# A four-layer conditional kernel: both chunks of a batch pair first, layer-0 adapters ahead of w1, the convolution band on GpSimd, group-two x1 in one go

## The chip, the cores and the metric

The kernel runs on one core of a Trainium2 chip. The metric is the time of one execution on the device in microseconds (us), the median of several runs. A trace of one execution, taken by the hardware profiler, stands beside it; it has its own time and, inside it, a span from the first to the last instruction.

## The reference

The input x has 8 batches of 128 tokens with 512 features, in fp32. Four layers are added to it one after the other:

```python
x = x + L0(x)   # x @ W0.T + bias0 + (x @ A0[id0[b]].T) @ B0[id0[b]].T      rank 16
x = x + L1(x)   # x @ W1[id1[b]].T                                            one of 16 weights for each batch
x = x + L2(x)   # x * sigmoid(conv5(mean of the first length[b] features))    one gate for each token
x = x + L3(x)   # x @ W3.T + bias3 + scale * (x @ A3[id3[b]].T) @ B3[id3[b]].T
```

The convolution has 5 taps and runs over the 128 tokens of a batch. The mean is masked by position < length[b].

## The kernel before

Each fp32 operand of a product is split in two: a high part, rounded to the type that TensorE multiplies at full rate (fp32r), written by ScalarE (the functions named raise), and the low part, the remainder, written by VectorE (the functions named lower). A product is then three matmuls: hi by hi, hi by lo and lo by hi. GpSimd adds the identity to the raw weights before they are split, so that x + L(x) is one product.

Layer 0 is computed transposed, for two groups of four batches. The first group goes chunk by chunk (a chunk is 128 of the 512 input features) into four PSUM banks, in the order in which x and w0 arrive: chunk 0 and chunk 1 in halves of two batches (a pair), chunks 2 and 3 whole. The second group goes by output columns (`layer0_column`, `oc` 0 to 3). `low_rank0` and `add_low_rank0` are the adapters, h0 the product between their two factors. x1T is the result of layer 0 with its bias; group two of it is `x1T(1, oc)`. Layer 1 then takes one batch at a time (`layer1(b)`); x2 is its result, copied out by ScalarE (`copy_x2`), summed under the mask by VectorE (`sum_x2`) and transposed by TensorE (`transpose_x2`), which runs inside `layer1(b + 1)`. ScalarE and VectorE split the transposed x2 (`raise_x2T`, `lower_x2T`), and `layer3(b)` starts when `x2T_hi` is there. The masked sums become gates by a matmul against `band`, a 128 by 128 matrix with the five taps on its diagonals (`convolve`, inside `layer3`). h3 is for layer 3 what h0 is for layer 0. From then on TensorE alternates `layer3(b)` and `layer1(b + 2)`.

Each engine runs its own list in the written order; a wait on a semaphore holds up all that is behind it on that engine. The raw buffers are shared: the third weight of layer 1, w1 of batch 2, lies in `x_raw`, the fourth in `w0_raw`; raw adapters of layer 0 lie in `w3_raw`, `x_raw` and `w0_raw`. All large loads are issued by SP in one list, and the small ones of ids by ScalarE, of taps, lengths and bias0 by GpSimd.

Lines of the profile that matter: L443 is the subtraction of VectorE for every low part, L510 the masked sum, L535 a step of the band, L234 and L261 GpSimd's additions of the identity, L242, L248 and L250 GpSimd's split of the layer-3 adapter factor (`split_a3`), L255 its low part of the other factor, L327 ScalarE's raise of w1, L358 that of x1T, L370 the copy of x2, L376 the raise of x2T. On TensorE L634 to L663 are chunks 0 and 1, L670 chunk 2, L708 the end of the adapters of layer 0, L724 to L729 layer 1, L740 the transposes, L760 to L770 layer 3.

## Time and profile before

| | |
|---|---|
| median of 3 runs | 98.24 us (98.17 to 99.07) |
| the profiled execution | 98.18 us, of it span 96.4 us |
| TensorE (PE) matmuls busy | 90.0 us, 93% of the span |
| VectorE (DVE) busy | 71.1 us, 74% |
| ScalarE (ACT) busy | 54.5 us, 57% |
| GpSimd (POOL) busy | 53.5 us, 56% |
| mean granted TensorE clock | 0.991 |
| read from HBM | 17.58 MB |

Rows of the timeline have the start in us, then the length in us, the engine (PEld is its weight load, SPq and the like a queue), the line, the operation, the output and inputs by their names without buffer numbers, the shape, and a count where several alike are merged; the length of a merged row runs from the first start to the last end. In brackets stands how long the engine was idle before, and what ended it. Lengths of matmuls overlap, since the engine is pipelined, so their pace is read from start to start.

### The profile page before, as it was taken

To read this page: it belongs to the slowest core of one execution; us is meant where nothing else is said; L and a number is where in the kernel's file an instruction comes from. 1 tells how busy PE (TensorE), PEld (TensorE's weight loads), DVE (VectorE), ACT (ScalarE), POOL (GpSimd) and SP (SyncE) were. 2 spreads that over 40 slices of the span, in tenths; PEclk is the share of its full clock that TensorE was granted. 3 is DMA by queue.
4 is the path that set the end of the run, shared out by engine and by line. 5 is a ranking of instruction groups with operands and counts; after the bars stand their busy time and mean duration, and the time that the engine had idled before them with its cause. 6 is when DMAs were issued, how large, how long until landed. Compare 5 with 4: busy or idle time off the path is not lost. (4 is left out here: it accounts for less than half of the span.)

```text
span 96.4 us, 1712 instructions
## 1 busy us (share of the span) xinstructions
PE 90.0 (93%) x529; PEld 75.6 (78%) x529; DVE 71.1 (74%) x122; ACT 54.5 (57%) x100; POOL 53.5 (56%) x66
## 2 busy tenths in 40 slices
PE   5995999999999999899999999999998999999950
PEld 4794978888888888688888888888886888888820
DVE  0434969996999939999996966999389998534430
ACT  6112769805999974948667458541786643244200
POOL 2021491070288989328999963702699999705000
PEclk9999999999999999999999999999999999999996
DMA  1969999999960698993007830079998042200203
GB/s 43 232 184 402 389 399 401 260 388 399 391 228 10 156 336 225 417 401 132 7 19 211 314 130 0 24 202 308 383 333 319 0 138 94 109 7 0 109 0 109
DMA packets 8942, 19.78 MB, mean 205 GB/s; under 512 B 998, under 2 KB 2534, under 8 KB 8934
## 3 DMA queue, kind: packets, MB, share of 16 engines
q1 hardware_dynamic: 8688, 19.54, 57.9%
q0 software_dynamic: 96, 0.01, 1.0%
q10 hardware_dynamic: 150, 0.13, 0.4%
q8 instruction: 4, 0.07, 0.3%
q14 instruction: 4, 0.03, 0.1%
HBM read 17.58 MB, written 2.10 MB: 204 GB/s over the span
## 5 line engine op out<-in xcount | busy, mean ns | idle before, releaser
L443 DVE TENSOR_TENSOR w_lo<-w_raw,w_hi 128x1024 fp32r<-128x1024 f32 (+2 forms) x17 | 18.1, 1076 | 1.3 <-ACT w_hi L313 0.7
L443 DVE TENSOR_TENSOR x_lo<-x_raw,x_hi 128x1024 fp32r<-128x1024 f32 (+2 forms) x18 | 16.1, 916 | 0.9 <-ACT x_hi L302 0.6
L255 POOL TENSOR_TENSOR b_cat<-ab_raw,b_cat 32x512 fp32r<-32x512 f32 x8 | 13.1, 1641 | 4.8 <-ACT b_cat L340 4.8
L261 POOL TENSOR_TENSOR w_raw<-w_raw,identity_halo 128x256 f32<-128x256 f32 x8 | 8.9, 1127 | 8.1 <-DMA w_raw<-w1T_dram 8.0
L261 POOL TENSOR_TENSOR x_raw<-x_raw,identity_halo 128x256 f32<-128x256 f32 x8 | 7.1, 895 | 11.2 <-DMA x_raw<-w1T_dram 11.2
L234 POOL TENSOR_TENSOR w_raw<-w_raw,identity_halo 128x128 f32<-128x128 f32 x8 | 8.1, 1020 | 9.0 <-DMA w_raw<-w0T_dram 8.4
L760 PE MATMUL bank<-w_hi,x2T_hi 128*128 128x512 f32 x32 | 13.0, 405 | 0.0
L761 PE MATMUL bank<-w_lo,x2T_hi 128*128 128x512 f32 x32 | 12.6, 394 | 0.0
L327 ACT CAST x_hi<-x_raw 128x1024 fp32r<-128x1024 f32 x8 | 8.2, 1055 | 2.3 <-POOL x_raw L261 2.3
L376 ACT CAST x2T_hi<-bank 128x512 fp32r<-128x512 f32 x8 | 4.7, 586 | 7.5 <-PE bank L740 7.5
L327 ACT CAST w_hi<-w_raw 128x1024 fp32r<-128x1024 f32 x8 | 8.3, 1050 | 0.9 <-POOL w_raw L261 0.9
L443 DVE TENSOR_TENSOR x2T_lo<-bank,x2T_hi 128x512 fp32r<-128x512 f32 x8 | 5.5, 690 | 4.4 <-ACT x2T_hi L376 4.2
L767 PE MATMUL bank<-w_hi,x2T_lo 128*128 128x512 f32 x32 | 8.7, 395 | 0.0
L443 DVE TENSOR_TENSOR h_cat<-bank,h_cat 32x128 fp32r<-32x128 f32 (+1 forms) x10 | 3.7, 365 | 6.5 <-ACT h_cat L352 4.1
L525 DVE SCALAR_TENSOR_TENSOR w_raw<-bank,gate_plus,bias_rows 128x512 f32<-128x512 f32 (+1 forms) x9 | 6.1, 687 | 1.8 <-issue 1.7
L767 PEld LDWEIGHTS bank<-w_hi,x2T_lo 128*128 128x128 f32 x32 | 5.9, 188 | 1.3
L760 PEld LDWEIGHTS bank<-w_hi,x2T_hi 128*128 128x128 f32 x32 | 6.0, 189 | 1.1
L761 PEld LDWEIGHTS bank<-w_lo,x2T_hi 128*128 128x128 f32 x32 | 6.0, 189 | 1.0
L724 PE MATMUL bank<-x_hi,x1T_hi 128*128 128x512 f32 x16 | 6.7, 416 | 0.0
L724 PE MATMUL bank<-w_hi,x1T_hi 128*128 128x512 f32 x16 | 6.6, 411 | 0.0
L686 PE MATMUL bank<-x_hi,w_hi 128*128 128x512 f32 x16 | 6.4, 397 | 0.0
L725 PE MATMUL bank<-x_lo,x1T_hi 128*128 128x512 f32 x16 | 6.3, 394 | 0.0
(111 smaller groups left out, 227.0 us busy)
## 6 DMA issues: line engine op xcount, KB each, us to landing
w_raw<-w1T_dram SPq DMA_DIRECT2D x8, 512.0 KB, 8.3
x_raw<-w1T_dram SPq DMA_DIRECT2D x8, 512.0 KB, 4.9
ab_raw<-ab_dram SPq DMA_DIRECT2D x8, 288.5 KB, 5.4
out_dram<-w_raw SPq DMA_DIRECT2D x7, 256.0 KB, 2.0
w_raw<-ab_dram SPq DMA_DIRECT2D x6, 288.0 KB, 7.4
x_raw<-xT_dram SPq DMA_DIRECT2D x2, 512.0 KB, 8.0
w_raw<-w3T_dram SPq DMA_DIRECT2D x4, 256.0 KB, 8.5
x_raw<-xT_dram SPq DMA_DIRECT2D x2, 384.0 KB, 5.7
```

Of the source, the lines that this page charges most:

```text
L234: nc.gpsimd.tensor_tensor(diagonal, diagonal, identity, ALU.add).then_inc(done, 1)
L255: nc.gpsimd.tensor_tensor(b_lo, ab3_raw[0:G, b % 2, B_COLS], b_lo.bitcast(F32), ALU.subtract).then_inc(b3_lo_ready, 1)
L261: nc.gpsimd.tensor_tensor(d, d, identity.unsqueeze(1).broadcast_to([P, 2, P]), ALU.add).then_inc(w1_plus_i, 1)
L327: nc.scalar.copy(half_of(w1_hi[b % 4], half), half_of(w1_raw[b % 4], half)).then_inc(w1_hi_ready, 1)
L443: return nc.vector.tensor_tensor(out_, full, hi.bitcast(F32), ALU.subtract)
L525: nc.vector.scalar_tensor_tensor(out=x4[b % 2][:, cols], in0=ps_l3[b % 2][:, cols], scalar=gate_plus_1[:, b:b + 1], in1=bias3_rows[:, cols ...
L686: nc.tensor.matmul(ps, w0_hi[:, c, rows], x_hi[1][:, c, :], start=(c == 0), stop=False)
L724: nc.tensor.matmul(ps, hi[:, c, rows], w1_hi[b % 4][:, c, :], start=(c == 0), stop=False)
L725: nc.tensor.matmul(ps, hi[:, c, rows], w1_lo[b % 4][:, c, :], start=False, stop=False)
L760: nc.tensor.matmul(ps, hi[:, tokens(c)], w3_hi[:, c, :], start=(c == 0), stop=False)
L761: nc.tensor.matmul(ps, hi[:, tokens(c)], w3_lo[:, c, :], start=False, stop=False)
L767: nc.tensor.matmul(ps, lo[:, tokens(c)], w3_hi[:, c, :], start=False, stop=False)
```

## The change

SP loads chunks 0 and 1 of the first batch pair in one transfer, then both of the second pair, then w0 chunk 2, then chunks 2 and 3 of x for all four batches, and w0 chunk 3 by itself; TensorE multiplies both chunks of the first pair, then both of the second. SP loads all eight layer-0 adapters ahead of the first two w1, and ScalarE and VectorE split them and x1T of group one ahead of these w1. GpSimd makes the band, out of eight operations, in place of VectorE's five; its partial diagonals lie in the buffer of the masked sum, so the first masked sum writes elsewhere and the second waits for the band. ScalarE writes all four `x1T(1, oc)` in a row, ahead of w1 of batch 2. In the loop over batches VectorE makes the low part of h3 and opens the gate ahead of the next masked sum. No matmul is added or removed.

On GpSimd, after the identity is added to the four quarters of w3 (L234) and before the adapter factor of layer 3 is scaled and split (a_scaled, a_cat) and the identity is added to w1 of batch 2 (x_raw). Before:

```order
L261 TENSOR_TENSOR x_raw<-x_raw,identity_halo 128x2x128 x2
L234 TENSOR_TENSOR w_raw<-w_raw,identity_halo 128x128 x4
L242 TENSOR_TENSOR a_scaled<-ab_raw 128x64
L248 TENSOR_TENSOR a_cat<-a_scaled,zero 128x8x16
L250 TENSOR_TENSOR a_cat<-a_scaled,a_cat 128x8x16
L261 TENSOR_TENSOR x_raw<-x_raw,identity_halo 128x2x128 x2
L255 TENSOR_TENSOR b_cat<-ab_raw,b_cat 32x512
```

Now (L238 and L265 are the additions of the identity, L272 to L278 the band):

```order
L265 TENSOR_TENSOR x_raw<-x_raw,identity_halo 128x2x128 x2
L238 TENSOR_TENSOR w_raw<-w_raw,identity_halo 128x128 x4
L272 TENSOR_TENSOR masked<-identity_halo,conv_taps 128x128 x4
L272 TENSOR_TENSOR band<-identity_halo,conv_taps 128x128
L274 TENSOR_TENSOR masked<-masked 128x256
L276 TENSOR_TENSOR masked<-masked 128x128
L278 TENSOR_TENSOR band<-band,masked 128x128
L246 TENSOR_TENSOR a_scaled<-ab_raw 128x64
L252 TENSOR_TENSOR a_cat<-a_scaled,zero 128x8x16
L254 TENSOR_TENSOR a_cat<-a_scaled,a_cat 128x8x16
L265 TENSOR_TENSOR x_raw<-x_raw,identity_halo 128x2x128 x2
L259 TENSOR_TENSOR b_cat<-ab_raw,b_cat 32x512
```

Eight operations stand between the additions to w3 and everything that follows on this engine.

On ScalarE, from w1 of batches 0 and 1 to the first x2T. Before:

```order
L327 CAST x_hi<-x_raw 128x1024 x2
L317 CAST w_hi<-w_raw 128x512 x4
L346 CAST h_cat<-bank 64x512
L340 CAST b_cat<-ab_raw 96x512
L370 COPY ab_raw<-bank 128x512
L358 ACTIVATE x1T_hi<-bank,bias_cols 128x512 x2
L327 CAST x_hi<-x_raw 128x1024 x2
L376 CAST x2T_hi<-bank 128x512
```

Now:

```order
L376 ACTIVATE x1T_hi<-bank,bias_cols 128x512 x4
L345 CAST w_hi<-w_raw 128x1024 x2
L345 CAST x_hi<-x_raw 128x1024 x2
L335 CAST w_hi<-w_raw 128x512 x4
L364 CAST h_cat<-bank 64x512
L358 CAST b_cat<-ab_raw 96x512
L388 COPY ab_raw<-bank 128x512
L376 ACTIVATE x1T_hi<-bank,bias_cols 128x512 x4
L345 CAST x_hi<-x_raw 128x1024 x2
L394 CAST x2T_hi<-bank 128x512
```

w1 of both batches went behind x1T of group one, and two more x1T of group two stand ahead of w1 of batch 2 (the second x_hi<-x_raw row of each list) and so ahead of x2T.

The diff, cut to its core:

```diff
-            load_x_chunks(0, 1, PAIRS[1], x_first_loaded[1])
+            load_x_chunks(0, 2, PAIRS[0], x_first_loaded[0])
             sp.dma_start(w0_raw[:, 0, HALVES[0]], w0T[:, HALVES[0]]).then_inc(w0_loaded[0], DMA)
             load_chunk(w0_raw, w0T, 1, w0_loaded)
-            for k in range(2):
-                load_x_chunks(1, C, PAIRS[k], x_rest_loaded[k])
-            sp.dma_start(half_of(w0_raw, 1), w0T[:, 2 * D:].rearrange("p (c n) -> p c n", c=2)).then_inc(w0_loaded[2], DMA)
+            load_x_chunks(0, 2, PAIRS[1], x_first_loaded[1])
+            load_chunk(w0_raw, w0T, 2, w0_loaded)
+            load_x_chunks(2, C, slice(0, GROUP), x_rest_loaded)
+            load_chunk(w0_raw, w0T, 3, w0_loaded)
             for k in range(2):
                 sp.dma_start(x_raw[1][:, 2 * k:2 * k + 2, :, :].rearrange("p b c s -> p b (c s)"),
                              xT[GROUP + 2 * k:GROUP + 2 * k + 2, :, :].rearrange("b p n -> p b n")).then_inc(x_pair_loaded[k], DMA)
             sp.wait_ge(ids_loaded, 3 * DMA)
-            for b in range(GROUP):
+            for b in range(B):
                 load_ab0(b)
-            load_w1(0)
-            for b in range(GROUP, B):
-                load_ab0(b)
-            load_w1(1)
+            for b in range(2):
+                load_w1(b)
...
+            def make_band():
+
+                pool.wait_ge(taps_and_lengths_loaded, 2 * DMA)
+                for t in range(TAPS):
+                    diagonal = band[:, :] if t == TAPS - 1 else band_parts[:, tokens(t)]
+                    nc.gpsimd.tensor_tensor(diagonal, identity_halo[:, t:t + P], conv_taps[:, t:t + 1].broadcast_to([P, P]), ALU.mult).then_inc(band_step, 1)
+                pool.wait_ge(band_step, TAPS)
+                nc.gpsimd.tensor_tensor(band_parts[:, 0:2 * P], band_parts[:, 0:2 * P], band_parts[:, 2 * P:4 * P], ALU.add).then_inc(band_step, 1)
+                pool.wait_ge(band_step, TAPS + 1)
+                nc.gpsimd.tensor_tensor(band_parts[:, 0:P], band_parts[:, 0:P], band_parts[:, P:2 * P], ALU.add).then_inc(band_step, 1)
+                pool.wait_ge(band_step, TAPS + 2)
+                nc.gpsimd.tensor_tensor(band[:, :], band[:, :], band_parts[:, 0:P], ALU.add).then_inc(band_step, 1)
...
             for c in range(C):
                 add_identity(w3_raw, c, w3_loaded[c], w3_plus_i)
+            make_band()
...
                 nc.scalar.copy(w0_hi[:, c, :], w0_raw[:, c, :]).then_inc(w0_hi_ready, 1)
 
-            def raise_w0_first():
-
-                act.wait_ge(w0_first_loaded, DMA)
...
-            raise_w0_first()
-            raise_w0(1)
-            raise_x_half()
+            for c in range(2):
+                raise_w0_halves(c)
+            raise_x_second_pair()
...
+            raise_w0(2)
             for c in range(2, C):
                 raise_x(0, c)
-            for c in range(2, C):
-                raise_w0(c)
+            raise_w0(3)
             for c in range(C):
                 raise_x(1, c)
             for b in range(GROUP):
                 raise_a0(b)
             for b in range(GROUP):
                 raise_b0(b)
+            for b in (4, 5):
+                raise_a0(b)
+                raise_b0(b)
             raise_h0(0)
-            for half in range(2):
-                raise_w1(0, half)
-            for b in range(GROUP, B):
+            for b in (6, 7):
                 raise_a0(b)
+                raise_b0(b)
             for oc in range(C):
                 raise_x1T(0, oc)
-            for b in range(GROUP, B):
-                raise_b0(b)
-            for half in range(2):
-                raise_w1(1, half)
+            for b in range(2):
+                for half in range(2):
+                    raise_w1(b, half)
             for c in range(C):
                 raise_w3(c)
             raise_h0(1)
             raise_b3(0)
             copy_x2(0)
-            for oc in range(2):
+            for oc in range(C):
                 raise_x1T(1, oc)
             for half in range(2):
                 raise_w1(2, half)
@@ -424,12 +443,8 @@
                     raise_w1(b + 2, 1)
                 if b + 1 < B:
                     copy_x2(b + 1)
-                if b == 0:
-                    raise_x1T(1, 2)
                 gate_rows(b)
                 raise_h3(b)
-                if b == 0:
-                    raise_x1T(1, 3)
...
+                    dve.wait_ge(w3_lo_ready, C)
                 else:
                     dve.wait_ge(row_sum_ready, b)
-                nc.vector.scalar_tensor_tensor(out=masked[:, :], in0=position[:, :], scalar=length[:, b:b + 1], in1=x2[b % 2],
+                if b == 1:
+                    dve.wait_ge(band_step, TAPS + 3)
+                scratch = x4[0] if b == 0 else masked[:, :]
+                nc.vector.scalar_tensor_tensor(out=scratch, in0=position[:, :], scalar=length[:, b:b + 1], in1=x2[b % 2],
                                                op0=ALU.is_lt, op1=ALU.mult, accum_out=row_sum[:, b:b + 1]).then_inc(row_sum_ready, 1)
 
...
-            raise_x_half(0, 0)
-            lower_x_half(0, 0)
-            raise_x_half(0, 1)
-            lower_w0_first(HALVES[1], w0_first_hi_ready, w0_first_lo_ready)
-            lower_x_half(0, 1)
-            lower_w0_first(HALVES[0], w0_hi_ready, w0_lo_ready)
-            raise_x_half(1, 0)
-            lower_x_half(1, 0)
-            lower_w0(1)
-            lower_x_half(1, 1)
+            raise_x_half(0)
+            lower_x_half(0)
+            lower_w0_half(0)
+            raise_x_half(1)
+            lower_x_half(1)
+            lower_w0_other_half(0)
+            lower_w0_half(1)
+            lower_w0_other_half(1)
+            lower_x_second_pair()
+            lower_w0(2)
             for c in range(2, C):
                 lower_x(0, c)
-            for c in range(2, C):
-                lower_w0(c)
+            lower_w0(3)
             for c in range(C):
                 lower_x(1, c)
             for b in range(GROUP):
                 lower_a0(b)
             for b in range(GROUP):
                 lower_b0(b)
+            for b in (4, 5):
+                lower_a0(b)
+                lower_b0(b)
+            lower_h0(0)
+            for b in (6, 7):
+                lower_a0(b)
+                lower_b0(b)
+            for oc in range(C):
+                lower_x1T(0, oc)
+            for b in range(2):
+                for half in range(2):
+                    lower_w1(b, half)
             dve.wait_ge(taps_and_lengths_loaded, 2 * DMA)
             nc.vector.tensor_copy(length[:, :], length_int[:, :]).then_inc(length_ready, 1)
-            dve.wait_ge(identity_ready, 1)
-            make_band()
+            lower_w3(0)
+            lower_h0(1)
+            for c in range(1, C):
+                lower_w3(c)
             dve.wait_ge(length_ready, 1)
             nc.vector.reciprocal(inv_length[:, :], length[:, :]).then_inc(inv_length_ready, 1)
-            lower_h0(0)
-            for half in range(2):
-                lower_w1(0, half)
-            for oc in range(C):
-                lower_x1T(0, oc)
-            for b in range(GROUP, B):
-                lower_a0(b)
-            for b in range(GROUP, B):
-                lower_b0(b)
-            lower_w1(1, 0)
-            lower_h0(1)
-            lower_w1(1, 1)
-            lower_w3(0)
...
-            lower_w3(1)
             lower_x1T(1, 0)
             sum_x2(0)
-            lower_w3(2)
-            lower_x2T(0)
-            lower_w3(3)
-            lower_w1(2, 0)
-            lower_h3(0)
-            open_gate(0)
-            lower_w1(2, 1)
-            lower_x1T(1, 1)
-            sum_x2(1)
-            lower_x2T(1)
-            result(0, slice(0, D))
-            lower_w1(3, 0)
-            lower_h3(1)
-            open_gate(1)
-            lower_w1(3, 1)
-            sum_x2(2)
-            lower_x1T(1, 2)
-            lower_x2T(2)
-            lower_w1(4, 0)
-            lower_h3(2)
-            lower_x1T(1, 3)
-            open_gate(2)
-            lower_w1(4, 1)
-            result(1, slice(0, D))
-            sum_x2(3)
-            for b in range(3, B):
-                if b < B - 1:
+            for oc in range(1, C):
+                lower_x1T(1, oc)
+            for b in range(B):
+                if 0 < b < B - 1:
                     result(b - 1, slice(0, D))
                 lower_x2T(b)
                 if b == B - 1:
                     result(b - 1, slice(0, D))
                 if b + 2 < B:
                     lower_w1(b + 2, 0)
+                lower_h3(b)
+                open_gate(b)
                 if b + 1 < B:
                     sum_x2(b + 1)
-                lower_h3(b)
-                open_gate(b)
                 if b + 2 < B:
                     lower_w1(b + 2, 1)
             for cols in HALVES:
...
-
-                pe.wait_ge(w0_hi_ready, 2)
-                for k in range(2):
-                    rows = slice(2 * k * S, (2 * k + 2) * S)
-                    pe.wait_ge((x_half_hi_ready, x_hi_ready)[k], (3, 1)[k])
+            def layer0_first_pair():
+
+                rows = slice(0, 2 * S)
+                for c in range(2):
+                    pe.wait_ge(x_half_hi_ready, c + 1)
+                    for ocs, hi_ready, lo_ready in (((2, 3), w0_half_hi_ready, w0_half_lo_ready), ((1, 0), w0_hi_ready, w0_lo_ready)):
...
+
+            def layer0_second_pair():
+
+                rows = slice(2 * S, 4 * S)
+                pe.wait_ge(x_hi_ready, 1)
+                for c in range(2):
                     for oc in range(C):
-                        nc.tensor.matmul(ps_l0[0][oc][:, rows], w0_hi[:, 1, oc * P:(oc + 1) * P], x_hi[0][:, 1, rows], start=False, stop=False)
-                    pe.wait_ge(x_half_lo_ready, 3 + k)
+                        nc.tensor.matmul(ps_l0[0][oc][:, rows], w0_hi[:, c, oc * P:(oc + 1) * P], x_hi[0][:, c, rows], start=False, stop=False)
                     for oc in range(C):
-                        nc.tensor.matmul(ps_l0[0][oc][:, rows], w0_hi[:, 1, oc * P:(oc + 1) * P], x_lo[0][:, 1, rows], start=False, stop=False)
-                    pe.wait_ge(w0_lo_ready, 2)
+                        nc.tensor.matmul(ps_l0[0][oc][:, rows], w0_lo[:, c, oc * P:(oc + 1) * P], x_hi[0][:, c, rows], start=False, stop=False)
+                pe.wait_ge(x_half_lo_ready, 3)
+                for c in range(2):
                     for oc in range(C):
-                        nc.tensor.matmul(ps_l0[0][oc][:, rows], w0_lo[:, 1, oc * P:(oc + 1) * P], x_hi[0][:, 1, rows], start=False, stop=False)
```

## Rows read from the trace of the kernel before

**Rows 1.** The page, part 1: engine, busy us, share of the span, instructions.
```profile
PE 90.0 (93%) x529; PEld 75.6 (78%) x529; DVE 71.1 (74%) x122; ACT 54.5 (57%) x100; POOL 53.5 (56%) x66
```

**Rows 2.** Timeline of TensorE, the start.
```profile
1.09 3.36 PE L787 MATMUL bank<-h_cat 96*128 96x512 f32 x7 [1.09 <-DVE h_cat L539]
...
5.62 0.56 PE L634 MATMUL bank<-x_hi,w_hi 128*128 128x256 f32 x2
6.02 0.40 PE L637 MATMUL bank<-x_lo,w_hi 128*128 128x256 f32 x2
...
9.03 0.71 PE L657 MATMUL bank<-x_hi,w_hi 128*128 128x256 f32 x4 [0.98 <-DVE x_hi L447]
...
12.36 1.17 PE L670 MATMUL bank<-x_hi,w_hi 128*128 128x512 f32 x4 [0.19 <-ACT w_hi L306]
```

**Rows 3.** DMA issues from 2.6 to 3.0 us: count, size, us to landing.
```profile
w_raw<-w0T_dram SPq DMA_DIRECT2D x1, 256.0 KB, 4.5
w_raw<-w0T_dram SPq DMA_DIRECT2D x1, 128.0 KB, 2.5
```

**Rows 4.** Timeline of TensorE, 37 to 43 us and 73 to 75 us.
```profile
37.37 1.90 PE L708 MATMUL bank<-h_cat,b_cat 96*128 96x128 f32 x16
...
40.32 0.40 PE L725 MATMUL bank<-x_lo,x1T_hi 128*128 128x512 f32 x1
40.97 0.63 PE L740 MATMUL bank<-identity_halo,ab_raw 128*128 128x128 f32 x4 [0.26 <-DVE x1T_lo L496]
...
42.82 0.39 PE L760 MATMUL bank<-w_hi,x2T_hi 128*128 128x512 f32 x1
...
73.00 1.08 PE L767 MATMUL bank<-w_hi,x2T_lo 128*128 128x512 f32 x4
74.34 0.47 PE L770 MATMUL bank<-b_cat,h_cat 96*128 96x512 f32 x1 [0.26 <-DVE h_cat L443]
```

**Rows 5.** Timeline of VectorE, 23 to 41 us.
```profile
23.36 0.69 DVE L443 TENSOR_TENSOR h_cat<-bank,h_cat 32x512 fp32r<-32x512 f32 x1 [0.67 <-ACT h_cat L346]
24.32 2.36 DVE L443 TENSOR_TENSOR w_lo<-w_raw,w_hi 128x1024 fp32r<-128x1024 f32 x2 [0.27 <-ACT w_hi L327]
...
32.57 1.21 DVE L443 TENSOR_TENSOR x_lo<-x_raw,x_hi 128x1024 fp32r<-128x1024 f32 x1
35.37 0.69 DVE L443 TENSOR_TENSOR h_cat<-bank,h_cat 32x512 fp32r<-32x512 f32 x1 [1.60 <-ACT h_cat L346]
...
37.23 2.81 DVE L443 TENSOR_TENSOR w_lo<-w_raw,w_hi 128x512 fp32r<-128x512 f32 x2
...
40.74 0.74 DVE L510 SCALAR_TENSOR_TENSOR masked<-position,length,ab_raw 128x512 f32<-128x512 f32 x1
```

**Rows 6.** Timeline of GpSimd, 7 to 40 us.
```profile
7.29 0.41 POOL L234 TENSOR_TENSOR w_raw<-w_raw,identity_halo 128x128 f32<-128x128 f32 x1 [1.71 <-DMA w_raw<-w0T_dram]
...
29.68 4.37 POOL L234 TENSOR_TENSOR w_raw<-w_raw,identity_halo 128x128 f32<-128x128 f32 x1 [0.23 <-DMA w_raw<-w3T_dram]
34.01 0.29 POOL L242 TENSOR_TENSOR a_scaled<-ab_raw 128x64 f32<-128x64 f32 x1
34.38 0.40 POOL L248 TENSOR_TENSOR a_cat<-a_scaled,zero 128x128 fp32r<-128x128 f32 x1
...
35.28 0.63 POOL L261 TENSOR_TENSOR x_raw<-x_raw,identity_halo 128x256 f32<-128x256 f32 x1
...
37.77 1.72 POOL L255 TENSOR_TENSOR b_cat<-ab_raw,b_cat 32x512 fp32r<-32x512 f32 x1
```

**Rows 7.** Timeline of ScalarE, 25 to 42 us.
```profile
25.96 2.42 ACT L358 ACTIVATE x1T_hi<-bank,bias_cols 128x512 fp32r<-128x512 f32 x4
...
38.05 1.27 ACT L358 ACTIVATE x1T_hi<-bank,bias_cols 128x512 fp32r<-128x512 f32 x2
39.20 2.01 ACT L327 CAST x_hi<-x_raw 128x1024 fp32r<-128x1024 f32 x2
41.63 0.59 ACT L376 CAST x2T_hi<-bank 128x512 fp32r<-128x512 f32 x1 [0.42 <-PE bank L740]
```

More of the change, by code:

```diff
@@ L77, in layers_kernel @@
         conv_taps, band = sb("conv_taps", [P, TAPS]), sb("band", [P, P])
+        band_parts = masked
         bias0_cols, bias3_rows = sb("bias0_cols", [P, C]), sb("bias3_rows", [P, D])
@@ L142, in by_batch, with second_pair @@
             return x[:, c, :].rearrange("p (b s) -> p b s", b=GROUP)
+        def second_pair(x):
+            return x[:, 0:2, 2 * S:4 * S].rearrange("p c (b s) -> p b c s", b=2)
         block = ctx.enter_context(nc.Block())
@@ L650, in layer0_second_chunk @@
-            def layer0_second_chunk():
-                pe.wait_ge(w0_hi_ready, 2)
-                for k in range(2):
-                    rows = slice(2 * k * S, (2 * k + 2) * S)
-                    pe.wait_ge((x_half_hi_ready, x_hi_ready)[k], (3, 1)[k])
+            def layer0_first_pair():
[3 more added lines that the diff above has]
+                    for ocs, hi_ready, lo_ready in (((2, 3), w0_half_hi_ready, w0_half_lo_ready), ((1, 0), w0_hi_ready, w0_lo_ready)):
+                        pe.wait_ge(hi_ready, c + 1)
+                        for oc in ocs:
+                            nc.tensor.matmul(ps_l0[0][oc][:, rows], w0_hi[:, c, oc * P:(oc + 1) * P], x_hi[0][:, c, rows], start=(c == 0), stop=False)
+                        pe.wait_ge(x_half_lo_ready, c + 1)
+                        for oc in ocs:
+                            nc.tensor.matmul(ps_l0[0][oc][:, rows], w0_hi[:, c, oc * P:(oc + 1) * P], x_lo[0][:, c, rows], start=False, stop=False)
+                        pe.wait_ge(lo_ready, c + 1)
+                        for oc in ocs:
+                            nc.tensor.matmul(ps_l0[0][oc][:, rows], w0_lo[:, c, oc * P:(oc + 1) * P], x_hi[0][:, c, rows], start=False, stop=False)
```

94 lines of the change are left out of this document (36 added, 58 removed).

## The prediction

> **What bounds the kernel now.** I read the page's busy shares first: TensorE is busy for 93% of the span [rows 1]. So a change can only gain what TensorE waits, and costs whatever it makes TensorE wait. The timeline of TensorE shows all its waits of any size. At the start the first products on chunk 1 come 0.98 us after the engine fell idle, and chunk 2 begins at 12.36 [rows 2]. In the middle the transposes start at 40.97, though the product before them, started at 40.32, makes room after some 0.23: a wait of 0.42 on x1T_lo. At 74.34 it waits for the low part of h3: four products from 73.00 at 0.23 each end at 73.92, so 0.42 again [rows 4]. That is nearly all there is to win. Layer 3 begins at 42.82 with no wait, and from there TensorE runs almost without a gap; a delay of `layer3(0)` is never caught up. So I ask two things: when does TensorE arrive at `layer3(0)`, and when is `x2T_hi` there.
>
> The timelines of VectorE and GpSimd show a second bound. GpSimd's addition of the identity to one quarter of w3 takes 0.41 alone (7.29) and took 4.37 at 29.68; it ends at 34.05, 0.3 us after VectorE's run of subtractions ended (32.57 + 1.21 = 33.78, then idle until 35.37) [rows 5, 6]. The other way round, two w3 subtractions of 0.6 each took 2.81 from 37.23, while GpSimd's 37.77 operation ran to 39.49 [rows 5, 6]. So where VectorE reads two operands from SBUF, the two engines take turns: one's work is the other's wait. An operation of VectorE that reads PSUM doesn't take part in this as far as these rows show.
>
> **The parts of the change.**
> *Start.* w0 chunk 1 landed at 2.69 + 4.5 = 7.2 [rows 3]. If it does so again, its half is raised by 7.6 and TensorE has 36 products of 256 columns left until chunk 2, against 24 in 9.03 to 12.36 [rows 2]: at 0.125 each (24 in 3.0 us) 4.5 us, so 12.1. Chunks 2 of w0 and x no longer come behind the rest, so no wait follows. Gain 0.3. The ends: nothing, since the first transfer of x is twice as large and may hold up the first product; and 1.2, if w0 chunk 1 comes earlier (see the fourth case). I take 0.3, by the landing that the trace has.
> By the Trainium skill (DMA: Bandwidth & Descriptors, section Anatomy of one DMA) a transfer costs about 2 us and its bytes at 436 GB/s, an estimate of 2.6 us for this one; the 4.5 of the row speaks against it here, and the sum would be 0.9 lower by it if nothing else came to bind.
> *Adapters ahead of w1.* The same bytes lie ahead of w3, so w3 lands as before: its last quarter was waited for until 29.68 [rows 6]. No cost on TensorE: the adapters were early, and w1 of batch 0 is needed only at the start of layer 1, about 34.2.
> *The band leaves VectorE.* Nothing won: VectorE stood idle 0.67 behind it until 23.36, waiting for h0 [rows 5].
> *h3 ahead of the sum.* The wait at 74.34 goes: −0.42. *x1T(1, 0) ahead of the sum and w3* takes the wait at 40.97 away: TensorE is ready for `layer3(0)` at 42.82 − 0.42 − 0.3 = 42.1.
> *What x2T now stands behind.* ScalarE raises all x1T(1, oc), then w1 of batch 2, and only then x2T. w1 of batch 2 needs the identity from GpSimd, which now has the band in front of it. ScalarE's four x1T of group one start 0.3 earlier, at 25.66, and take 2.42 [rows 7]; the first w1 raise takes 1.0, so VectorE starts on w1 at 29.1 and, ScalarE being faster (1.0 against 1.18 each), doesn't pause. From 29.1 on the two engines share the following, one at a time:
> - VectorE: four halves of w1 at 1.18 (2.36 for two), four w3 quarters at 0.6, the first masked sum 0.74 [rows 5]: 7.8;
> - GpSimd: the last quarter of w3, 0.41; the band, seven operations of 128 columns at 0.41 and one of 256 at 0.63 with three waits on itself of 0.08 (34.01 + 0.29 to 34.38): 3.7; split_a3, 34.01 to 35.28, 1.3; the first identity of w1, 0.63 [rows 6]: 6.0.
> Sum 13.8, so 42.9. Waits of GpSimd on itself can hide behind VectorE: I take 42.6. The ends: 41.4, if w3 lands early enough for three more GpSimd operations before 29.1; 43.5, if its third quarter is late too. Before, this identity was ready at 35.9 (35.28 + 0.63).
> Then ScalarE raises w1 of batch 2 in 2.0 and x2T in 0.6 [rows 7], and TensorE follows 0.1 later: `layer3(0)` at 45.3 in place of 42.82, +2.5. TensorE stands still from 42.1 to 45.3. Work behind it: `convolve(0)` finds its band (done some 2 us before that identity), w1 of batch 2 has its low part by 47.5 and is needed at 49.
>
> **Sum.** 98.18 + 2.5 − 0.4 = **100.3 us** for the profiled execution; the median of the runs is 98.24, 0.06 above it, which I leave out. The start's gain is spent in the wait.
>
> **Rivals.**
> *The clock falls in the gap.* Same as above, and in those 3.2 us TensorE's clock drops to its lower level. For it: at the start the seven warm-up products took 0.45 each, against 1.17 for four at 12.36, and the pace rose only between the pairs at 5.62 and 6.02, 4.7 us after the first [rows 2]. Half of as much work, 2.35 us, would be lost: 102.6. Against it: the gap of 0.98 ended at 9.03 cost no clock. No row has a longer one. The Trainium skill (TensorE: Matmul & The Clock Gate, section HAM oscillation) has matmuls start slow after a wait for data; no run here shows it.
> *ScalarE alone sets x2T.* If the band doesn't collide, since its operands are small or GpSimd gets the turns in VectorE's pauses, the identity of w1 is there by 40. ScalarE's chain is then 38.05 − 0.3 = 37.75, four x1T 2.42, w1 2.0, x2T 0.6 [rows 7]: 42.8, as before. Left is the 0.42 at 74: 97.8. For it: two pauses of VectorE in the stretch (for h0 and for x1T); against it: the 4.37.
> *Faster: no collision and an early start.* As the last, and w0 chunk 1 lands in 2.5 us as the 128 KB one did [rows 3], near 4.7 in place of 7.2. Then ScalarE's and TensorE's chains both move up by 1.2 in place of 0.3: 97.8 − 0.9 = 96.9. It decides from a landing before 6.0 on, and only if GpSimd is in time; where GpSimd binds, an earlier TensorE just waits longer.
>
> **Chances.** Forecast with its ends (`layer3(0)` at 44.1 to 46.2, so 99.0 to 101.1): 0.54. Clock falls (101.4 to 102.8): 0.16. ScalarE alone (97.3 to 98.6): 0.18. Early start as well (96.4 to 97.3): 0.12. About 1% can be told from no change: 97.3 to 99.2. Faster than that: the last case less its edge, 0.11; within: ScalarE alone and the lowest edge of the forecast, 0.19; slower: 0.70. The range 97.4 to 102.0 leaves out the last case and the upper half of the clock's.
>
> **What would show it.** In the trace of the changed kernel: a wait of TensorE of about 3 us ahead of the first L760-like product of layer 3, released by ScalarE's x2T; ScalarE idle before it raises w1 of batch 2, released by GpSimd; single band operations on GpSimd of over 1 us during VectorE's w1 subtractions; `layer3(0)` at 45.3; no wait at h3 in the loop; chunk 2 at 12.1. The forecast is wrong if GpSimd's band ends before 38, or if ScalarE is never idle between x1T(1, 3) and w1; the start is wrong if w0 chunk 1 lands away from 7.2.

## The result and the profile after

The changed kernel takes 100.43 us (median of 4 runs, 100.14 to 100.57) against 98.36 us before (4 runs on the same chip, 98.17 to 99.07): a ratio of 1.020, with a 95% interval of 1.014 to 1.026. It is slower by 2%. The profiled execution took 100.57 us with a span of 98.8, against 98.18 and 96.4; the forecast for it was 100.3. Ratios, here and below, leave out runs more than 1.5% above the fastest of the same kernel, so they can differ a little from the quotient of the medians given.

The page, part 1, of the changed kernel. It answers to [rows 1]: TensorE is busy for the same share, in a span that is 2.4 us longer.

```profile
PE 91.9 (93%) x535; PEld 77.7 (79%) x535; DVE 69.1 (70%) x116; ACT 54.9 (56%) x101; POOL 55.5 (56%) x74
```

The timeline of TensorE, the start, answers to [rows 2]:

```profile
4.85 0.79 PE L626 MATMUL bank<-x_hi,w_hi 128*128 128x256 f32 x2 [0.40 <-DVE x_hi L463]
...
7.80 0.63 PE L626 MATMUL bank<-x_hi,w_hi 128*128 128x256 f32 x2
...
9.94 0.63 PE L632 MATMUL bank<-x_hi,w_lo 128*128 128x256 f32 x2
10.36 0.88 PE L640 MATMUL bank<-x_hi,w_hi 128*128 128x256 f32 x4
11.08 0.64 PE L642 MATMUL bank<-x_hi,w_lo 128*128 128x256 f32 x4
```

Pairs of products start 0.43 us apart up to 10.36, and four products 0.48 apart from 11.08 on: the pace doubles there. Before, it doubled at 6.0 [rows 2]. Chunk 2 starts at 13.47, not at 12.36.

The timeline of TensorE, 41 to 46 us and 85 us, answers to [rows 4]:

```profile
41.58 0.60 PE L723 MATMUL bank<-identity_halo,ab_raw 128*128 128x128 f32 x4
...
42.49 1.07 PE L712 MATMUL bank<-x_hi,x1T_lo 128*128 128x512 f32 x4
45.13 0.50 PE L743 MATMUL bank<-w_hi,x2T_hi 128*128 128x512 f32 x1 [1.57 <-ACT x2T_hi L394]
...
85.23 0.50 PE L707 MATMUL bank<-w_hi,x1T_hi 128*128 128x512 f32 x1 [0.23 <-DVE w_lo L458]
```

The wait ahead of the transposes is gone. TensorE is ready for layer 3 at 42.49 + 4 × 0.23 = 43.41 and starts at 45.13: a new wait of 1.72 us, put down to `x2T_hi`. The wait at 74 is gone too, and there is one at 85.

ScalarE's timeline of that stretch, which answers to [rows 7], shows what `x2T_hi` came behind:

```profile
39.08 2.43 ACT L376 ACTIVATE x1T_hi<-bank,bias_cols 128x512 fp32r<-128x512 f32 x4
42.60 1.99 ACT L345 CAST x_hi<-x_raw 128x1024 fp32r<-128x1024 f32 x2 [1.10 <-POOL x_raw L265]
44.50 0.58 ACT L394 CAST x2T_hi<-bank 128x512 fp32r<-128x512 f32 x1
```

ScalarE stood idle for 1.10 us until GpSimd had put the identity on w1 of batch 2. GpSimd's timeline, to be held against [rows 6]:

```profile
30.70 2.52 POOL L238 TENSOR_TENSOR w_raw<-w_raw,identity_halo 128x128 f32<-128x128 f32 x2 [0.26 <-DMA w_raw<-w3T_dram]
33.18 3.96 POOL L272 TENSOR_TENSOR masked<-identity_halo,conv_taps 128x128 f32<-128x128 f32 x4
37.10 0.40 POOL L272 TENSOR_TENSOR band<-identity_halo,conv_taps 128x128 f32<-128x128 f32 x1
37.58 1.07 POOL L274 TENSOR_TENSOR masked<-masked 128x256 f32<-128x256 f32 x1
38.72 0.79 POOL L276 TENSOR_TENSOR masked<-masked 128x128 f32<-128x128 f32 x1
39.59 0.79 POOL L278 TENSOR_TENSOR band<-band,masked 128x128 f32<-128x128 f32 x1
...
41.93 1.24 POOL L265 TENSOR_TENSOR x_raw<-x_raw,identity_halo 128x256 f32<-128x256 f32 x2
```

The band takes from 33.18 to 40.38, 7.2 us, for operations of which one alone, at 37.10, takes 0.40. Its four first steps share 3.96 us with VectorE's subtractions. VectorE's timeline of the same stretch, to be held against [rows 5]:

```profile
30.37 2.58 DVE L458 TENSOR_TENSOR w_lo<-w_raw,w_hi 128x1024 fp32r<-128x1024 f32 x2
32.87 2.77 DVE L458 TENSOR_TENSOR x_lo<-x_raw,x_hi 128x1024 fp32r<-128x1024 f32 x2
...
37.27 2.79 DVE L458 TENSOR_TENSOR w_lo<-w_raw,w_hi 128x512 fp32r<-128x512 f32 x3
...
40.87 0.78 DVE L535 SCALAR_TENSOR_TENSOR w_raw<-position,length,ab_raw 128x512 f32<-128x512 f32 x1
```

Then GpSimd's adapter split and the identity follow, and the first identity frees ScalarE at 42.6.

**Where the 2.3 us of the profiled execution come from.** The start of the first row sum and of the last `b_cat` by `h_cat` product cut the span in three; all executions below are cut at the same marks.

| us | chunk 2 starts | from there to the first row sum | from there to the last b_cat product |
|---|---|---|---|
| before | 12.36 | 31.37 | 48.68 |
| changed | 13.47 | 32.69 | 48.63 |
| difference | +1.11 | +1.32 | −0.05 |

The difference in the middle is the new wait, 1.72, less the wait of 0.42 at 40.97. The loop wins the wait at 74 (the step between row sums there was 7.39 instead of 6.9) and loses as much at 85 (a step of 7.41).

### The profile page after: what moved, and what is told of

Its sections match the earlier page's. It is cut to its first block, busy times and chain, and to the rows that moved or that the text cites. A ratio compares the mean times of both kernels' runs of the same rounds, so it can differ in the third digit from the quotient of the medians.

```text
span 98.8 us, 1728 instructions
## 1 busy us (share of the span) xinstructions
PE 91.9 (93%) x535; PEld 77.7 (79%) x535; DVE 69.1 (70%) x116; ACT 54.9 (56%) x101; POOL 55.5 (56%) x74
## 4 chain that ended last, share of the span: by engine, by line
PE 46%; DMA 17%; POOL 12%; DVE 9%; SPq 6%; issue 5%; ACT 1%; DVEq 1%; ACTq 0%
DMA x_raw<-xT_dram 9%; PE bank L743 8%; DMA w_raw<-w3T_dram 8%; PE bank L744 7%; PE bank L750 6%; PE bank L712 6%; PE bank L707 5%; PE bank L708 5%; PE bank L765 4%; POOL masked L272 4%; SPq L155 3%; PE bank L723 3%; POOL w_raw L238 3%; DVE x_lo L458 3%; DVE b_cat L458 2%
## 5 line engine op out<-in xcount | busy, mean ns | idle before, releaser
L259 POOL TENSOR_TENSOR b_cat<-ab_raw,b_cat 32x512 fp32r<-32x512 f32 x8 | 14.2, 1769 | 12.8 <-ACT b_cat L358 12.8
L458 DVE TENSOR_TENSOR w_lo<-w_raw,w_hi 128x1024 fp32r<-128x1024 f32 (+2 forms) x18 | 18.8, 1056 | 2.0 <-ACT w_hi L324 1.2
L458 DVE TENSOR_TENSOR h_cat<-bank,h_cat 32x128 fp32r<-32x128 f32 (+1 forms) x10 | 3.7, 365 | 12.7 <-ACT h_cat L370 10.9
L265 POOL TENSOR_TENSOR w_raw<-w_raw,identity_halo 128x256 f32<-128x256 f32 x8 | 6.0, 767 | 9.9 <-DMA w_raw<-w1T_dram 9.9
L238 POOL TENSOR_TENSOR w_raw<-w_raw,identity_halo 128x128 f32<-128x128 f32 x8 | 5.7, 723 | 9.5 <-DMA w_raw<-w0T_dram 8.9
L708 PE MATMUL bank<-w_lo,x1T_hi 128*128 128x512 f32 x16 | 6.3, 393 | 0.0
```

The costliest lines, as they stand in the source:

```text
L238: nc.gpsimd.tensor_tensor(diagonal, diagonal, identity, ALU.add).then_inc(done, 1)
L259: nc.gpsimd.tensor_tensor(b_lo, ab3_raw[0:G, b % 2, B_COLS], b_lo.bitcast(F32), ALU.subtract).then_inc(b3_lo_ready, 1)
L265: nc.gpsimd.tensor_tensor(d, d, identity.unsqueeze(1).broadcast_to([P, 2, P]), ALU.add).then_inc(w1_plus_i, 1)
L458: return nc.vector.tensor_tensor(out_, full, hi.bitcast(F32), ALU.subtract)
L708: nc.tensor.matmul(ps, hi[:, c, rows], w1_lo[b % 4][:, c, :], start=False, stop=False)
```

## The experiments

All ratios are to the kernel before on the same chip and in the same session, whose medians were 98.88 us (e1 to e4), 98.97 (e5 to e8) and 98.75 (e9 to e12). The theory, A: ScalarE's list, held by GpSimd's band, which takes turns with VectorE, sets layer 3 of batch 0. The rivals are told with each. At the end a table cuts every profiled execution as above. Three single runs are in no ratio: one of e5 (151.96 us, mean granted clock 0.58), one of e10 (130.41 us, 0.68) and one of e11 (312.25 us, at full clock, cause unknown).

**e1: the changed start alone, on the kernel before.** Its loads in short:

```diff
-            load_x_chunks(0, 1, PAIRS[0], x_first_loaded[0])
-            load_x_chunks(0, 1, PAIRS[1], x_first_loaded[1])
+            load_x_chunks(0, 2, PAIRS[0], x_first_loaded[0])
...
+            load_x_chunks(0, 2, PAIRS[1], x_first_loaded[1])
+            load_chunk(w0_raw, w0T, 2, w0_loaded)
+            load_x_chunks(2, C, slice(0, GROUP), x_rest_loaded)
+            load_chunk(w0_raw, w0T, 3, w0_loaded)
```

> The kernel before with only the new start (loads of both chunks of a pair, products in that order). In the changed kernel chunk 2 began at 13.47 where it was 12.36 before, because the products of 256 columns ran at 0.21 us each until 10.4, where before their pace rose to 0.12 at 6.0. Theory A (the start costs by itself, and all of it reaches the end since nothing else binds): chunk 2 at 13.4 to 13.6, layer 3 of batch 0 at 43.8, time +1.0 us, 99.2 to 99.4. Rival B (the start is made up for further on, because w1 and the adapters come no later): +0.3 or less. Rival C (the late rise of the pace was chance of that execution): chunk 2 at 12.1 to 12.4, time as before.

Measured: 99.29 us (98.14 to 101.13, 10 runs), ratio 1.001 (0.995 to 1.007). In its profile chunk 2 starts at 12.60, 0.24 later than before. So theory A's 13.4 to 13.6 fell, and no gain or loss by the start shows on this kernel: the interval runs from −0.5 to +0.7 us. What it costs at chunk 2 differs from execution to execution (0.24 here, 1.11 in the changed kernel's). The profiled execution took 99.46, and 0.95 of what it lost lies in the loop, where `h_cat` is waited for again, longer than before (idle 0.90 at 75.61, against 0.26 at 74.34).

**e2: eight warm-up products in place of seven.** The start of the changed kernel has a gap of 0.40 after them; an eighth fills it.

```diff
-WARM_UPS = 7
+WARM_UPS = 8
```

> The changed kernel with eight warm-up products in place of seven, which fills the 0.40 us that TensorE stood idle ahead of its first real product at 4.85. Theory A (the idle stretch there is what put the rise of the pace off): the pace of the 256-column products rises near 6 to 7 us, chunk 2 begins at 12.1 to 12.5, and the time falls by what GpSimd lets through, 0.2 to 1.0 us. Rival B (the rise does not hang on that gap): 0.21 us each until about 10.4, chunk 2 at 13.4 to 13.6, time unchanged within 0.1 us.

Measured: 100.83 us (99.63 to 103.48, 4 runs), ratio 1.013 (1.001 to 1.024). The gap is gone (the first product starts at 4.67) and chunk 2 starts at 12.33, within theory A's range; but the pace doubles only near 8.2, which neither side had. e12, the changed kernel again, has that too, behind a gap of 0.19. And in e5's profile, with seven warm-ups and no gap, the pace doubles only at 9.3. So filling the gap is not enough for an early fast pace; whether it helps at all, single profiles can't tell. Two of the four runs had the mean granted clock down (0.983 and 0.966).

**e3: GpSimd makes the band earlier,** in its idle time ahead of the identities of w1.

```diff
+            make_band()
             for b in range(2):
...
-            make_band()
```

> The changed kernel with the same eight band operations on GpSimd, but placed ahead of the identity of w1 of batch 0, where GpSimd stood idle for 9.3 us. Theory A (it is the place of the band, behind which the identity of w1 of batch 2 waited): ScalarE no longer waits between x1T(1,3) and w1 of batch 2 (1.10 us in the changed kernel), layer 3 of batch 0 starts at 44.0 to 44.1 in place of 45.13, time 99.2 to 99.5. Rival B (GpSimd's turns against VectorE delay that identity whatever stands ahead): ScalarE still waits over 0.5 us, time above 99.9.

Measured: 99.69 us (99.29 to 100.37, 4 runs), ratio 1.013 (1.003 to 1.022). GpSimd starts the band at 18.28, ScalarE no longer waits for GpSimd, and layer 3 of batch 0 starts at 43.31 without a wait. But TensorE has two new waits. Its timeline:

```profile
41.45 0.63 PE L723 MATMUL bank<-identity_halo,ab_raw 128*128 128x128 f32 x4 [0.38 <-DVE x1T_lo L517]
...
44.78 0.35 PE L731 MATMUL bank<-row_sum,band 128*128 128x1 f32 x2 [0.33 <-DVE x2T_lo L458]
```

And the row of VectorE's timeline that made both low parts late, three w3 subtractions of some 0.6 each in 3.46 us, beside GpSimd's `b_cat` and identities:

```profile
36.95 3.46 DVE L458 TENSOR_TENSOR w_lo<-w_raw,w_hi 128x512 fp32r<-128x512 f32 x3
```

Taking the band out of that stretch confirms that it held ScalarE. It also shows who then loses the turns: VectorE, since GpSimd's next work moves up into the same stretch. These waits are the likely reason why the median is above the forecast of 99.2 to 99.5; the profiled execution took 99.29.

**e4: the old start on the changed kernel** (the diff of e1, the other way round).

> The changed kernel with the old start put back (loads, order of the products, split of chunks 0 and 1). Theory A (layer 3 of batch 0 is set by the shared turns of GpSimd and VectorE up to w1 of batch 2, which begin when ScalarE raises w1 of batch 0, 1.0 us earlier here, but hold w3's late quarters): layer 3 of batch 0 at 44.2 to 44.9, time 99.6 to 100.3. Rival B (TensorE's own chain sets it): it moves up by the whole 1.0, to 44.1, time 99.4. Rival C (GpSimd waits for w3 from memory and nothing moves): 45.1, time 100.4.

Measured: 99.62 us (99.08 to 101.61, 11 runs), ratio 1.013 (1.009 to 1.017). In its profile chunk 2 starts at 12.34, 1.13 before the changed kernel's, but layer 3 only 0.55 sooner. The rows of ScalarE and of TensorE:

```profile
42.05 1.99 ACT L341 CAST x_hi<-x_raw 128x1024 fp32r<-128x1024 f32 x2 [1.59 <-POOL x_raw L261]
43.95 0.57 ACT L390 CAST x2T_hi<-bank 128x512 fp32r<-128x512 f32 x1
```

```profile
44.58 0.50 PE L743 MATMUL bank<-w_hi,x2T_hi 128*128 128x512 f32 x1 [2.06 <-ACT x2T_hi L390]
```

ScalarE waits longer for GpSimd, 1.59 instead of 1.10, and TensorE longer for ScalarE. This is theory A's mark: an earlier TensorE gets half of it back as waiting. The profiled execution took 101.61 us all the same, since the granted clock fell behind that wait. Stretches of TensorE (us, busy and products, granted clock, DMA share, GB/s):

```profile
45.00:46.00 1.00, 1.00 (x10) 1.00 0.84 210
46.00:47.00 1.00, 1.00 (x10) 0.60 0.23 85
47.00:48.00 1.00, 1.00 (x4) 0.50 0.00 0
48.00:49.00 1.00, 1.00 (x4) 0.50 0.00 0
49.00:50.00 1.00, 1.00 (x5) 0.69 0.00 0
```

From 47 to 49 the clock was at its lower level, 1.2 GHz. Between the first two row sums 8.45 us passed, where other steps take 6.9: 1.5 us lost. e2's profile shows the same after an idle time of the same 2.06 us.

**e5: x2T(0) ahead of w1 of batch 2 on ScalarE.** The edit that theory A stands or falls with; it touches neither GpSimd nor VectorE.

```diff
-            for half in range(2):
-                raise_w1(2, half)
             for b in range(B):
                 raise_x2T(b)
+                if b == 0:
+                    for half in range(2):
+                        raise_w1(2, half)
```

> The changed kernel with one edit: ScalarE raises x2T(0) ahead of the two halves of w1 of batch 2, where now it does so behind them. Theory A (the wait of TensorE ahead of layer 3 of batch 0 comes from ScalarE's order: its w1 cast is held until GpSimd's last identity, at 42.6, and x2T(0) stands behind it): x2T_hi is written at 41.6 to 42.2, layer 3 of batch 0 starts at 43.4 without a wait instead of at 45.13, and the run is 1.7 us shorter than the changed kernel, about 98.9 us. Rival B (x2T(0) is held by its own bank or by VectorE's low part, whatever ScalarE does): under 0.5 us is won, about 100.2. Rival C (the wait only moves to the low part of w1 of batch 2): a new wait near 47 to 49 us takes back over half, about 99.8.

Measured: 98.40 us (10 runs), ratio 0.995 (0.991 to 0.999). ScalarE's timeline:

```profile
41.37 0.59 ACT L394 CAST x2T_hi<-bank 128x512 fp32r<-128x512 f32 x1 [0.72 <-PE bank L724]
42.24 2.00 ACT L345 CAST x_hi<-x_raw 128x1024 fp32r<-128x1024 f32 x2 [0.28 <-POOL x_raw L265]
```

w1 of batch 2 still waits for GpSimd until 42.24, but nobody stands behind it now; layer 3 starts at 42.55 with no wait. One order in one engine's list is worth about 2 us: the ratio goes from 1.020 (1.015 when the changed kernel ran again, e12) to 0.995, and in the profiles 1.76 us of it lies in the middle. GpSimd is nearly as late as in the changed kernel (42.24 against 42.60), and it costs nothing. A third of a microsecond goes to the rival told with it: the first step of the loop takes 7.24 instead of 6.9, as TensorE waits for the low part of w1.

**e6: the sum ahead of h3 again,** on the changed kernel.

```diff
-                lower_h3(b)
-                open_gate(b)
                 if b + 1 < B:
                     sum_x2(b + 1)
+                lower_h3(b)
+                open_gate(b)
```

> The changed kernel with the old order of two steps of VectorE's loop: the sum over x2 of the next batch ahead of the low part of h and the gate, as in the kernel before. Theory A (putting h ahead took the wait for h_cat at 74 us away, 0.4 us, and gave it back as a wait for the low part of w1 at 85 us, 0.5 us, since the low part stands 0.75 us later and GpSimd's b_cat makes it wait): the wait at 85 is gone, one for h_cat of about 0.4 us is back, and the total stays within 0.3 us of the changed kernel's. Rival B (h ahead of the sum is worth the 0.4 us that was forecast): 0.4 us longer than the changed kernel, about 100.9. Rival C (the old order is the better): 0.5 us shorter, about 99.9.

Measured: 100.72 us (4 runs). Two took 99.29 and 99.72, the latter profiled; two took 101.71 and 101.75 with the mean granted clock down to 0.983, as in e4. That is too few for a ratio, so what follows is read from the profile. Between row sums each step of its loop takes 6.9 us: no wait at 85, and none for h3 either. Theory A's wait for h_cat didn't come back, B fell, and rival C held in the loop of this profile: the old order is shorter by 0.46 us (48.17 against 48.63 in the table). So the order isn't what took the wait for h3 away: it stays away without it. This is what stood ahead of h3 in the kernel before, in VectorE's timeline:

```profile
70.89 1.94 DVE L443 TENSOR_TENSOR x_lo<-x_raw,x_hi 128x1024 fp32r<-128x1024 f32 x1
72.75 1.12 DVE L510 SCALAR_TENSOR_TENSOR masked<-position,length,w_raw 128x512 f32<-128x512 f32 x1
```

beside it GpSimd, in its timeline of the kernel before:

```profile
71.78 2.58 POOL L261 TENSOR_TENSOR w_raw<-w_raw,identity_halo 128x256 f32<-128x256 f32 x2
```

and VectorE's same two steps in e6:

```profile
71.60 1.22 DVE L458 TENSOR_TENSOR x_lo<-x_raw,x_hi 128x1024 fp32r<-128x1024 f32 x1
73.29 0.75 DVE L535 SCALAR_TENSOR_TENSOR masked<-position,length,w_raw 128x512 f32<-128x512 f32 x1 [0.47 <-ACT w_raw L388]
```

The other parts of the change moved GpSimd's identity out of this collision (it runs at 70.39 in e6 and is over when the low part starts). That the load of w1 comes sooner in the loop now is the likely cause; it wasn't tried alone. The new start isn't the part that does it, since e1 has the new start and the wait.

In these two profiles the order itself only costs. In the changed kernel VectorE comes to the second low half of w1 behind the sum, at 82.87, and just then GpSimd's `b_cat` (82.38, 1.71 long) is running:

```profile
82.87 2.31 DVE L458 TENSOR_TENSOR w_lo<-w_raw,w_hi 128x1024 fp32r<-128x1024 f32 x1
```

Alone it takes 1.22. That is the wait at 85.

**e7: old start, early band and x2T first together; e8: besides, w1's low part ahead of the sum.** The edit of e8 on e7:

```diff
                 open_gate(b)
-                if b + 1 < B:
-                    sum_x2(b + 1)
                 if b + 2 < B:
                     lower_w1(b + 2, 1)
+                if b + 1 < B:
+                    sum_x2(b + 1)
```

> Three edits on the changed kernel together: the old start (one chunk at a time), GpSimd's band in its idle time before the identities of w1 (near 20 us) and x2T(0) ahead of w1 of batch 2 on ScalarE. Theory A (these three places are all that the changed kernel lost, and what it won, the wait of 0.42 us for x1T at 41, stays won): layer 3 of batch 0 starts at 42.4 against 42.82 before, the wait at 85 us stays, and the run is 98.0 to 98.5 us, within 0.5 us of the kernel before. Rival B (GpSimd and VectorE still take turns from 29 us on, and TensorE waits for x1T or for the low part of x2T): 98.8 to 99.3. Rival C (the granted clock falls in some place all the same): over 100.

> The kernel e7 with one more edit: in VectorE's loop the second half of w1's low part stands ahead of the sum over x2 of the next batch, so the order is h, gate, w1, sum. Theory A (the wait of 0.5 us at 85 us comes from the sum ahead of w1's low part and GpSimd's b_cat between them): w1's low part starts 0.7 us sooner, ahead of b_cat, the wait is gone and so is the one for h_cat at 74; 0.5 us less than e7, about 97.6. Rival B (b_cat then comes first anyway and the low part is as late as before): the same as e7. Rival C (the sum now comes too late for the products with the band, or the gate and the result after it do): a wait of 0.3 us or more at the row sums in every batch, 99 or more.

Measured: e7 98.60 us (97.51 to 99.94, 10 runs), ratio 0.995 (0.990 to 1.000); e8 98.27 us (97.11 to 99.15, 10 runs), ratio 0.993 (0.989 to 0.998). e7's time is just above theory A's range, and rival B's wait for the low part of x2T is there. The early band does what it did in e3, in e7's timeline of TensorE:

```profile
44.27 0.35 PE L732 MATMUL bank<-row_sum,band 128*128 128x1 f32 x2 [0.40 <-DVE x2T_lo L455]
```

With x2T first the early band isn't needed: TensorE wants the band at 43.6, and GpSimd has it at 40.0 in e5. The new order of e8 takes the late step of the loop away: 48.18 in place of 48.74 in the table. The medians of the runs differ by 0.3 us, less than the 0.5 forecast and less than their intervals.

**e9 to e12: the late band kept.** e9 is e5 with e8's order in VectorE's loop, e10 is e5 with e6's, e11 is e9 with the old start, e12 the changed kernel once more.

> The kernel e5 (the changed kernel with x2T(0) ahead of w1 of batch 2 on ScalarE) with one more edit: in VectorE's loop the second half of w1's low part ahead of the sum over x2, so h, gate, w1, sum. Theory A (the step of 7.4 us where every other batch takes 6.9, at the row sums of 78.4 and 85.8 in e5, is that sum ahead of w1's low part): all steps from 51 us on take 6.9, and the run is 0.5 us shorter than e5, near 97.8; the first step, 7.24 in e5, falls by up to 0.3 more. Rival B (GpSimd's operation of that stretch still comes between): the same as e5.

> The kernel e5 with one more edit: the old order of VectorE's loop, the sum over x2 ahead of h and the gate. Theory A (the wait for h_cat of the kernel before is gone by the moved adapters alone, as in e6, and h ahead of the sum only costs): 0.5 us shorter than e5, near 97.8, every step 6.9. Rival B (e6 escaped the wait for h_cat only because its loop ran late against the loads; here, 2 us sooner, the wait of 0.4 us comes back): near 98.3.

> The kernel e9 with the old start besides (one chunk at a time). If the start of two chunks costs by the moment at which TensorE's products reach their fast pace, which differs from run to run, and the old start hides a late moment behind its wait for x: chunk 2 at 12.3 to 12.5, 0.2 to 0.5 us less than e9 at the median. If the starts are equal as in e1 (ratio 1.001): the same within 0.3 us.

> The changed kernel itself once more beside the variants, for a comparison on one chip. Against the kernel before 1.5 to 2.3 us longer; ScalarE's w1 cast starts at 42.0 to 42.7 and layer 3 of batch 0 at 44.5 to 45.2. If a wait of TensorE of 2 us or more before it lets the granted clock fall, as in two other variants, such a run is near 101.5 to 102.

Measured: e9 97.82 us (97.18 to 98.53, 12 runs), ratio 0.993 (0.989 to 0.997); e10 98.49 us (12 runs), 0.996 (0.992 to 1.000); **e11 97.18 us** (6 runs), 0.986 (0.980 to 0.991); e12 100.67 us (99.50 to 101.36, 6 runs), 1.015 (1.009 to 1.022).

The step of 7.4 us is gone in the profiles of e9 and e10, as forecast, and the loop is shorter than e5's by 0.77 and 0.51 us. e10 has no wait for h_cat near 74, so its rival B fell there; only its first step is long (7.23), with the product by `h_cat` some 0.2 late at 46.95. The runs show little of this: the ratio is 0.993 for e9, 0.996 for e10 and 0.995 for e5, with intervals that overlap. So the gain of either order is shown in profiles alone. e11's median is 0.64 us below e9's, more than the 0.2 to 0.5 forecast, and its chunk 2 starts at 12.10, 0.57 sooner: here the old start is the better one, though e1 showed no difference.

e11 beats both kernels. Against the kernel before it keeps the adapters ahead of w1, x1T of group two in one go and the band on GpSimd, and in place of the rest has the old start, x2T first, and h, gate, w1, sum. No wait of TensorE shows in its profile from 34 us on.

e12's profiled execution (101.22 us) shows how far the turns differ from run to run: GpSimd's w3 identities took 5.00 us for four, and ScalarE's w1 came at 43.21, outside the 42.0 to 42.7 that I had given, layer 3 at 45.74. TensorE also waited for h_cat at 38.00 (idle 0.41) and for x1T_lo at 42.01 (0.57), waits that the changed kernel's first profile doesn't have. The clock stayed up though TensorE had idled 1.71; in another of the six runs, of 101.36 us, its mean was 0.983.

The table, from the profiled executions (starts of TensorE's products):

| | chunk 2 starts | to the first row sum | to the last b_cat product |
|---|---|---|---|
| before | 12.36 | 31.37 | 48.68 |
| changed | 13.47 | 32.69 | 48.63 |
| e12, the same again | 12.48 | 34.29 | 48.65 |
| e1, new start on the kernel before | 12.60 | 31.44 | 49.63 |
| e2, eight warm-ups | 12.33 | 33.19 | 50.15 (clock) |
| e4, old start | 12.34 | 33.28 | 50.21 (clock) |
| e3, early band | 12.80 | 31.98 | 48.72 |
| e6, sum first | 13.47 | 32.30 | 48.17 |
| e5, x2T first | 12.62 | 30.93 | 49.00 |
| e7, old start, early band, x2T first | 12.46 | 31.81 | 48.74 |
| e8, and w1 before sum | 13.12 | 31.59 | 48.18 |
| e9, x2T first, w1 before sum | 12.67 | 31.00 | 48.23 |
| e10, x2T first, sum first | 12.94 | 31.21 | 48.49 |
| e11, e9 with old start | 12.10 | 31.01 | 48.23 |

x2T first gives the middle: 30.9 to 31.2 in e5, e9, e10 and e11, where the changed kernel has 32.7 or 34.3. In the profiles the order of VectorE gives the loop: 0.8 us between e5 and e9. e9 and e11 differ by the start alone.

## Why the prediction was right, and where it was not

- **What x2T stands behind: shown.** ScalarE's w1 cast waited for GpSimd's identity behind the band, and x2T waited behind the cast; `layer3(0)` was forecast at 45.3 and came at 45.13. e5 shows the cause, e3 and e4 its two ends.
- **The sum of turns: right in kind, exact by luck.** It gave 42.6 for ScalarE's first w1 cast and the trace has 42.60. But the sum was 13.5 us from 29.1 on, and VectorE began on w1 at 30.37, since the start was late. From there it took 12.2 us, although two quarters of w3 were left for GpSimd, not one. Two misses of 1.3 us cancelled. The same stretch took 12.7 in e4 (29.34 to 42.05) and 13.8 in e12 (29.41 to 43.21). So the two engines didn't take strict turns all the way in the changed kernel (7.8 us of VectorE and 6.4 of GpSimd, by the prediction's prices, in 12.2), and from the true start the sum comes out 1.3 us too long there, 0.8 in e4 and 0.3 too short in e12: its ends of 41.4 and 43.5 were needed.
- **The start, a gain of 0.3 forecast: failed.** The landing was as forecast (w0 chunk 1, issued at 2.17, took 4.8 us, so about 7.0; forecast 7.2) and so were the 36 products left, from 7.80 on. The step that failed is the price of one product: I took 0.125 us from the row of the kernel before, read after its pace had doubled. Twelve of the 36 took 0.213 each (7.80 to 10.36), and the 24 others 0.130. So chunk 2 came at 13.47 and not at 12.1. Rows 2 had both paces; I used the slow one only for a rival.
- **TensorE ready at 42.1: 43.41,** for the same reason. The 3.2 us of idle time forecast became 1.72. The end barely changed, since `x2T_hi` hung on GpSimd, whose stretch with VectorE was shorter than the sum by what it began late. The forecast of the time was better than that of its parts, and in this it was lucky.
- **x1T(1, 0) ahead of the sum, −0.42 at 41: as forecast** in this profile, and hidden in the wait for `x2T_hi`. It isn't so in every execution: e12 waits for x1T_lo again.
- **h3 ahead of the sum, −0.42: failed.** The wait at 74 went, but the total of the loop moved by −0.05. I had asked what the order does for h3 and not what comes later by it: w1's low part, 0.75 later, met `b_cat`. And e6 and e10 have no wait for `h_cat` near 74, though they have the old order.
- **Adapters ahead of w1, and taking the band off VectorE: no cost and no gain seen on TensorE** in the changed kernel, as forecast; the cost came by the band's new place on GpSimd. In e11 the middle is 0.36 shorter than before and the loop 0.45; which of the parts that it keeps gives this was not taken apart.
- **ScalarE alone sets x2T (0.18, 97.8 us), and the same with an early start (0.12, 96.9 us): fell.** Both asked for w1's identity by 40, and it came at 42.6.
- **The clock in the gap, given 0.16:** it didn't come about in the profiled execution, where the idle time was 1.57 us, nor in the three other runs (mean clock 0.998 or more), but in one run of the same kernel in e12, and in the profiles of e2 and e4, at 2.06. There the price was 1.5 us, where I had worked out 2.35. In e4's windows the clock reads 1.00 up to 46, 1.4 us behind the start at 44.58, and is down only then; in the changed kernel's profile it isn't down at all. By the Trainium skill (TensorE: Matmul & The Clock Gate, section HAM oscillation) matmuls start slow after a wait for data. The traces agree in part: the fall came in the two profiles with a wait of 2.06 us and in none with a shorter one, and it came behind the start of the work.
- **A transfer's time:** the 256 KB of w0 chunk 1 took 4.8 us, where the row of the kernel before had 4.5. The Trainium skill (DMA: Bandwidth & Descriptors, section Anatomy of one DMA) has 2 us and the bytes at 436 GB/s for a transfer on the GpSimd path, an estimate of 2.6 us for this size. This one was issued by SP with others in the queue, and the measurement decides: the row was the better guide.

The sum came out 0.3 us low: the loop took 0.4 us more than forecast and the step from `layer3(0)` to the first row sum 0.1 more, while `layer3(0)` itself came 0.2 sooner. The start's miss, 1.3 us on when TensorE is ready, only made the wait shorter.

## What to carry over

When a step is moved in an engine's list, ask for each step behind it who needs it and when, and put the one that the busiest engine needs first (x2T) ahead of the one that hangs on a third engine (w1 behind GpSimd's identity): here that was worth about 2 us and moved two lines. Where two engines slow each other down, add up their work over the stretch to get the time at which the last of it is done, and give the sum a range: here it was off by up to 1.3 us. And price a product at the pace of its own stretch: near the start of a kernel, look for the row at which the pace changes, and ask whether the change moves work to the slow side.

## What the runs showed of the hardware

- **The fast pace came later with the new start.** Products reached it at about 5.3 to 7.3 us in the five profiles with the old start (the kernel before, e4, e7, e8 and e11), and at about 8.2 to 10.8 in the nine with the new one, the eight warm-ups of e2 included. The column of the granted clock reads full speed there all the time, so the rows don't tell what sets it. With the old start a late moment costs less, because TensorE then waits for x anyway (0.68 us in e11 up to 1.38 in e4). That is the likely reason for e11's lead over e9, and it was not tried by itself. It stays open what delays the pace.
- **GpSimd and VectorE slow each other down both ways.** GpSimd's four band steps of 0.40 took 3.96 in the changed kernel and 5.40 in e6. VectorE's low part of 1.22 took 2.31 beside `b_cat`, and 2.53 in e1's loop.
- **The clock fell to 1.2 GHz for about 3 us after an idle time of 2.06 us** in two profiles of TensorE (e2 and e4), and not after 1.17, 1.57 and 1.71 (e6, the changed kernel and e12). What decides it, no run here tells.
